# A long matmul chain issued ahead of a short reciprocal chain, and weight loads four times as large, in an attention and mixture-of-experts layer

## The chip, the cores and the metric

The kernel runs on one Trainium2 chip, on all eight of its NeuronCores, in one launch. Cores 2b and 2b+1 share batch element b: each computes 2048 of its 4096 query rows. No data goes between cores. The time is that of the slowest core, in microseconds (us) of device time.

## The reference

```python
x = L0_attn_hidden_states                       # (4, 4096, 1024)
x = x + layernorm(attn(layernorm(x)))           # 16 heads of 64, relative positions
x = x + layernorm(moe(layernorm(x)))            # 8 experts, top 2, no activation
...
idx = clip(pos[None, :] - pos[:, None], -20, 20) + 20
attn = softmax((q @ k.T + q . rel_k[idx]) / 8)
out = (attn @ v + attn . rel_v[idx]) @ Wo.T + bo
...
for e in range(8):                              # gates[:, e] is 0 for 6 of 8 experts
    y = y + gates[:, e:e+1] * ((xt @ w_in[e].T) @ w_out[e].T)
```

## The kernel before

Each core goes through ten phases with a barrier between them. Every engine has its own list of instructions, written out by hand and worked off in that order; engines meet at semaphores only. Two phases matter here.

**The attention phase (P4)** has 64 groups: 8 head pairs, 2 heads in each (`hh`), 4 query groups `g` of four query tiles (`qtl`, 128 queries each). A group starts with `fpm` (TensorE, L882: q times the 41 relative keys into `ps_mf`), which VectorE copies to `P_sb` (`fpe`, L892). From `P_sb` VectorE builds biases and a table that goes to HBM and back, skewed, as `C_sb`. Then for each query tile: scores of 2048 keys into `ps_s` (`fs0`, L994), `C_sb` added by VectorE (L1008), exp by ScalarE (L1036), scores of the other 2048 keys (`fs1`, L1055), exp (L1096), and a chain of small GpSimd and VectorE steps that makes row sums (`zg_sb`) and the 41 collected weights (`aev_sb`). The exponentials are transposed on TensorE in batches of eight tiles (L838) through two PSUM banks `ps_t` and copied by VectorE to `expT` (L850). The batches of one query tile are issued between the scores of the next one; those of the last tile of a group come behind the others, with nothing between.

Then comes the group's tail. TensorE's list has, in this order: the four last transpose batches; `fat` (L1356, transposes `aev_sb` into `ps_t`); `fzt_` (L1372, transposes `zg_sb` into `ps_mf`); `fzb` (L1388, spreads the reciprocals over 64 rows of `ps_mf`); `fav` (32 matmuls of v and `expT`, L1399, then 4 short ones of the relative values and `aet_sb`, L1405, all into `ps_w`); and the next group's `fpm`. VectorE's has: the last copies of `expT`; `faev` (`aet_sb`, L1365); `fze` (L1380); the reciprocal `fzr` (L1384); `fre` (copies the spread reciprocals, L1393); `fwe` (L1420, `w_sb` = `ps_w` times them); and the next group's `fpe`. `fpm` waits for `fre`, as both use `ps_mf`.

**The weight phase (P7)** multiplies the two weight matrices of each of the 8 experts. First the expert's `wout` comes in 8 loads `woch` (two buffers; read as float32, written as bf16, issued from GpSimd), and is transposed by TensorE (L1763) through half of PSUM into `woT`. Then, in two passes `dch` over 32 chunks `jc`, a chunk of `win` (128 x 512, `wsl`, four buffers) is loaded and multiplied in 8 matmuls of 512 columns (L1802) into the eight banks of `ps_m`, which VectorE copies out behind the pass (L1820). All loads are issued by GpSimd in program order, each when TensorE has freed its buffer: those of `wsl`, then the next expert's first two `woch`.

Of the kernel before, what the change touches and what calls it, by code (L numbers as in the profile page):

```python
# [7 lines left out]
BF16 = mybir.dt.bfloat16  # L8
# [4 lines left out]
S, SQ, E, H, HD = 4096, 2048, 1024, 16, 64  # L13
NEXP, HID = 8, 4096
# [155 lines left out]
def build(upto="full", debug=(), mini=False, cut=None):  # L170
    nc = bass.Bass("TRN2", target_bir_lowering=False)
    mk = MK(nc, upto, debug, mini, cut)
# [24 lines left out]
    with outer:  # L197
# [3 lines left out]
        def sb(st, name, p, f, dt):  # L201
            return st.enter_context(nc.sbuf_tensor(name, [p, f], dt))
# [117 lines left out]
        with sAB:  # L320
# [4 lines left out]
            with sA:  # L325
# [7 lines left out]
                with sW:  # L333
# [87 lines left out]
                    with sX:  # L421
# [9 lines left out]
                        with mk.phase("P2_ln1_qkv"):  # L431
# [6 lines left out]
                            for tc in range(8):  # L438
                                buf = tc % 2
# [320 lines left out]
                with sT:  # L760
# [29 lines left out]
                    with mk.phase("P4_attn"):  # L790
# [10 lines left out]
                        vp_free = [0, 0]  # L801
# [52 lines left out]
                        for hp in HPS:  # L854
# [13 lines left out]
                            for hh in HHS:  # L868
                                h = 2 * hp + hh
                                qb = 64 * hh  # L870
                                for g in GS:
# [475 lines left out]
                                        continue  # L1347
                                    emit_tr_batches(*pending_tr, 4, 0)
                                    pending_tr = None
                                    bank = tb % 2  # L1350
                                    tb += 1

# [40 lines left out]
                                        return v.tensor_copy(rzb_sb[0:64, :], ps_mf[0:64, 0:512])  # L1393
                                    d_re = mk.v(fre, wait=[("pe", pzb)])
                                    misc_free = d_re
                                    def fav(t, hh=hh, buf=buf):
                                        last = None
                                        for jt in range(32):
                                            last = t.matmul(  # L1399
                                                ps_w[0:64, 0:512],  # L1400
                                                vp_sb[:, buf * S + jt * 128 + 64 * hh: buf * S + jt * 128 + 64 * hh + 64],
                                                expT[:, jt * 512:(jt + 1) * 512],
                                                start=(jt == 0), stop=False)
                                        for qtl in range(4):
                                            last = t.matmul(  # L1405
                                                ps_w[0:64, qtl * 128:(qtl + 1) * 128],
                                                relv_sb[0:41, 0:64],
                                                aet_sb[0:41, qtl * 128:(qtl + 1) * 128],
                                                start=False, stop=(qtl == 3))
                                        return last  # L1410
                                    pav = mk.t(fav, wait=[("dve", max(pst_free[0], pst_free[1], d_aet)),
                                                          ("vp%d" % buf, vl),
                                                          ("dve", psw_free),
                                                          ("gs", mk.cnt["gs"])])
                                    vp_free[buf] = pav
                                    expT_free = pav
                                    aet_read_pe = pav

                                    def fwe(v, hh=hh, hp=hp, g=g):
# [152 lines left out]
        with s_late:  # L1572
# [158 lines left out]
            with s7:  # L1731
                woT = sb(s7, "woT", 128, 32 * E, BF16)
                woch = sb(s7, "woch", 128, 2 * HID, BF16)
                wsl = sb(s7, "wsl", 128, 4 * 512, BF16)
                m_ev = sb(s7, "m_ev", 128, 8 * 512, BF16)
                ps_m = psum(s7, "ps_m", 128, 4096, F32)
                psm_b = ps_m[:].bitcast(BF16)
# [1 line left out]
                with mk.phase("P7_mbuild"):  # L1739
# [6 lines left out]
                    for e in range(NEXP):  # L1746
# [35 lines left out]
                        woT_ready = tevs[-1]  # L1782

                        for dch in range(2):
                            for jc in range(32):
                                slot = jc % 4

                                def fwi(g, e=e, jc=jc, dch=dch, slot=slot):
                                    srcw = bass.AP(win_d.tensor,
                                                   e * HID * E + jc * 128 * E + dch * 512,  # L1790
                                                   [[E, 128], [1, 512]])
                                    return g.dma_start(  # L1792
                                        out=wsl[:, slot * 512:(slot + 1) * 512], in_=srcw)
                                gwi = mk.gd(fwi, wait=[("pe", wsl_free[slot])],
                                            sem="wi7%d" % slot)

                                def fmm(t, jc=jc, dch=dch, slot=slot):
                                    last = None
                                    for dq in range(4):
                                        for oh in range(2):  # L1800
                                            bank = dq * 2 + oh
                                            last = t.matmul(  # L1802
                                                ps_m[:, bank * 512:(bank + 1) * 512],
                                                wsl[:, slot * 512 + dq * 128: slot * 512 + (dq + 1) * 128],
                                                woT[:, jc * E + oh * 512: jc * E + (oh + 1) * 512],
                                                start=(jc == 0), stop=(jc == 31))
                                    return last
                                waits = [("wi7%d" % slot, gwi), ("dve", woT_ready)]
                                if jc == 0:
# [183 lines left out]
```

How the kernel before makes its waits and increments, by code:

```python
                    def body(eng, ops=ops):  # L103
                        for wl, fn, inc, inc_by in ops:
                            for (s, val) in wl:
                                eng.wait_ge(mk.semh[s], val)
                            ins = fn(eng)
                            if inc is not None:
                                assert ins is not None
                                ins.then_inc(mk.semh[inc], inc_by)
```

## Time and profile before

| what | us |
|---|---|
| median of 2 timed runs | 8901.07 |
| the two runs | 8863.27, 8938.86 |
| profiled execution, own time | 8761.5 |
| its span, slowest core | 8760.0 |
| spans of the eight cores | 8675.0 to 8760.0 |
| P4, attention (about) | 900 to 6370 |
| P7, weights (about) | 6668 to 8190 |
| P8, applying the weights (about) | 8200 to 8660 |

The profile shows one execution of the slowest core. Times are counted from its first instruction. Busy time is that of an engine's instructions, PE is TensorE, DVE VectorE, ACT ScalarE, POOL GpSimd and SP SyncE, whose queue issues DMAs. A row that ends in brackets tells how long the engine was idle before it and whose signal ended that. PEclk is the share of TensorE's full clock that was granted: 0.50 is 1.2 GHz and 1.00 is 2.4 GHz.

### The profile page before, as it was taken

How to read it: one execution, taken by the hardware profiler on the slowest of the kernel's cores; microseconds unless marked ns; L12 is line 12 of the kernel's file. 1: busy time of each engine (PE TensorE's matmuls, PEld its weight loads, DVE VectorE, ACT ScalarE, POOL GpSimd, SP SyncE). 2: the span in 40 equal slices, each digit the busy share in tenths (PEclk: the TensorE clock that was granted, in tenths of full speed). 3: DMA queues.
4: the chain of work that ended last, by engine and by line, in shares of the span. 5: the costliest groups of instructions: out<-in, count | busy, mean ns of one | idle time of the engine just before them, and what ended most of it. 6: DMA issues, size and time to landing. Idle time of an engine off the chain costs nothing. (4 is left out here: it accounts for less than half of the span.)

```text
span 8760.0 us, 81898 instructions; the slowest of 8 cores (8675.0 to 8760.0 us)
## 1 busy us (share of the span) xinstructions
PE 4781.2 (55%) x23981; PEld 2436.1 (28%) x24144; DVE 2691.8 (31%) x6173; ACT 1233.5 (14%) x1818; POOL 1129.6 (13%) x3534
## 2 busy tenths in 40 slices
PE   4662444444445454444444454544444777777895
PEld 2220222222222222222222222222222344444342
DVE  2223333333333333333333333333353111111244
ACT  0110212121211212121212122121200000000000
POOL 0004111111111111111111111111100221112100
PEclk7875555555555555555555555555576887788997
DMA  3111000000000100000000000000034666656212
GB/s 61 55 66 51 16 16 15 22 12 16 21 16 12 26 12 16 23 15 16 22 16 12 25 12 16 22 16 15 13 106 76 99 98 109 107 96 97 62 39 84
DMA packets 334317, 356.80 MB, mean 41 GB/s; under 512 B 137259, under 2 KB 301099, under 8 KB 323638
## 3 DMA queue, kind: packets, MB, share of 16 engines
q0 software_dynamic: 91552, 159.45, 11.2%
q1 hardware_dynamic: 242326, 192.10, 7.5%
q8 instruction: 202, 3.31, 0.2%
q14 instruction: 237, 1.94, 0.1%
HBM read 393.96 MB, written 100.10 MB: 56 GB/s over the span
## 5 line engine op out<-in xcount | busy, mean ns | idle before, releaser
L1055 PE MATMUL ps_s<-kp_sb,q_fm 64*128 64x512 bf16 x1024 | 476.5, 616 | 1931.2 <-ACT exp_sb L1036 1931.2
L838 PE MATMUL ps_t<-ident,exp_sb 128*128 128x128 bf16 x8192 | 961.2, 311 | 412.7 <-DVE expT L850 326.7
L1036 ACT ACTIVATE exp_sb<-ps_s,blf_sb 128x148 bf16<-128x148 f32 (+30 forms) x496 | 561.6, 1137 | 3755.5 <-DVE ps_s L1008 3641.8
L838 PEld LDWEIGHTS ps_t<-ident,exp_sb 128*128 128x128 bf16 x8192 | 830.9, 145 | 763.6 <-issue 763.6
L850 DVE COPY expT<-ps_t 128x1024 bf16<-128x1024 bf16 x1024 | 682.0, 687 | 1174.3 <-PE ps_t L838 1173.8
L1802 PE MATMUL ps_m<-woT,wsl 128*128 128x512 bf16 x4008 | 913.2, 388 | 89.8 <-DMA m_sc<-m_ev 57.3
L1055 PEld LDWEIGHTS ps_s<-kp_sb,q_fm 64*128 64x128 bf16 x1024 | 108.1, 123 | 2150.4 <-issue 2150.4
L1096 ACT ACTIVATE exp_sb<-ps_s,blf_sb 128x2048 bf16<-128x2048 f32 (+2 forms) x272 | 507.4, 1866 | 591.1 <-PE ps_s L1055 471.9
L1399 PE MATMUL ps_w<-expT,vp_sb 128*64 128x512 bf16 x2048 | 585.3, 457 | 0.0
L1802 PEld LDWEIGHTS ps_m<-woT,wsl 128*128 128x128 bf16 x4096 | 406.0, 100 | 595.1 <-issue 137.8
L994 PE MATMUL ps_s<-kp_sb,q_fm 64*128 64x512 bf16 x1024 | 423.2, 556 | 221.2 <-ACT exp_sb L1096 215.6
L1870 PE MATMUL ps_y<-M_sb,x_fm 128*128 128x512 bf16 x2007 | 442.6, 381 | 34.9 <-DMA M_sb<-m_sc 32.8
L1763 PE MATMUL ps_m<-ident,woch 128*128 128x128 bf16 x2048 | 238.6, 309 | 274.9 <-DMA woch<-wout 138.8
L1792 POOL DMA_DIRECT2D wsl<-win x512 | 270.7, 530 | 800.5 <-PE ps_m L1802 799.7
L1399 PEld LDWEIGHTS ps_w<-expT,vp_sb 128*64 128x64 bf16 x2048 | 262.2, 131 | 395.3 <-issue 258.1
L1820 DVE CAST m_ev<-ps_m 128x512 bf16<-128x512 f32 x128 | 78.0, 682 | 954.4 <-PE ps_m L1802 954.4
L1763 PEld LDWEIGHTS ps_m<-ident,woch 128*128 128x128 bf16 x2048 | 208.2, 143 | 306.7 <-issue 306.7
L938 POOL MEMSET T_sb<- 128x128 f32 x256 | 48.3, 204 | 1818.0 <-DMA ttab<-T_sb 1817.7
L1917 ACT ACT_TABLE_LOAD x1 | 1.3, 1283 | 1994.6 <-DVE st L1913 1994.6
L1882 DVE SCALAR_TENSOR_TENSOR y_sb<-ps_y,gates_sb,y_sb 128x512 f32<-128x512 f32 x256 | 192.3, 751 | 281.0 <-PE ps_y L1870 281.0
L1870 PEld LDWEIGHTS ps_y<-M_sb,x_fm 128*128 128x128 bf16 x2048 | 200.9, 98 | 276.6 <-issue 36.6
L1388 PE MATMUL ps_mf<-zrec_sb,ones_f 1*64 1x512 f32 x128 | 123.7, 1067 | 280.4 <-DVE zrec_sb L1384 280.4
(219 smaller groups left out, 4018.2 us busy)
## 6 DMA issues: line engine op xcount, KB each, us to landing
woch<-wout POOLq DMA_DIRECT2D x64, 1024.0 KB, 8.8
wsl<-win POOLq DMA_DIRECT2D x512, 128.0 KB, 3.0
ttab<-T_sb SPq DMA_DIRECT2D x256, 147.5 KB, 2.4
C_sb<-ttab SPq DMA_DIRECT2D x256, 84.0 KB, 2.0
xt<-x_local SPq DMA_DIRECT2D x8, 2048.0 KB, 8.8
x<-xnew_sc SPq DMA_DIRECT2D x32, 512.0 KB, 3.8
m_sc<-m_ev SPq DMA_DIRECT2D x128, 128.0 KB, 3.6
M_sb<-m_sc POOLq DMA_DIRECT2D x8, 2048.0 KB, 9.0
```

What stands on the lines that cost most here:

```text
L838: last = t.transpose(ps_t[:, bank * 1024 + j * 128: bank * 1024 + (j + 1) * 128], exp_sb[:, par * S + jt * 128: par * S + (jt + 1) * 128], ...
L850: return v.tensor_copy(dest, ps_t[:, bank * 1024: bank * 1024 + 1024])
L994: last = t.matmul(ps_s[:, n * 512:(n + 1) * 512], qsl, kp_sb[qb:qb + 64, buf * S + n * 512: buf * S + (n + 1) * 512], start=True, stop=True)
L1036: return s.activation(out=exp_sb[:, par * S + a0: par * S + a1], in_=ps_s[:, a0:a1], func=AF.Exp, bias=bias, scale=SCL, accum_out=sc_sb[:, ...
L1055: last = t.matmul(ps_s[:, n * 512:(n + 1) * 512], qsl, kp_sb[qb:qb + 64, buf * S + 2048 + n * 512: buf * S + 2048 + (n + 1) * 512], start= ...
L1096: return s.activation(out=exp_sb[:, par * S + 2048 + a0: par * S + 2048 + a1], in_=ps_s[:, a0:a1], func=AF.Exp, bias=bias, scale=SCL, accu ...
L1399: last = t.matmul(ps_w[0:64, 0:512], vp_sb[:, buf * S + jt * 128 + 64 * hh: buf * S + jt * 128 + 64 * hh + 64], expT[:, jt * 512:(jt + 1) ...
L1763: last = t.transpose(psm_b[:, o:o + 128], woch[:, wb * HID + jc * 128: wb * HID + (jc + 1) * 128], ident[:])
L1792: return g.dma_start(out=wsl[:, slot * 512:(slot + 1) * 512], in_=srcw)
L1802: last = t.matmul(ps_m[:, bank * 512:(bank + 1) * 512], wsl[:, slot * 512 + dq * 128: slot * 512 + (dq + 1) * 128], woT[:, jc * E + oh * 5 ...
L1870: last = t.matmul(ps_y[:, bank * 512:(bank + 1) * 512], x2_fm[:, dc * SQ + tt * 128: dc * SQ + (tt + 1) * 128], M_sb[:, mb * 8 * E + dc * ...
L1882: return v.scalar_tensor_tensor(out=y_sb[:, tt * E + oc * 512: tt * E + (oc + 1) * 512], in0=ps_y[:, bank * 512:(bank + 1) * 512], scalar= ...
```

## The change

In P4, `fav` is cut in two. The 32 matmuls of v and `expT` (`fav1`) go ahead of `fat`, directly behind the last transpose batches; they wait for both banks of `ps_t` to be copied. The four short matmuls with `aet_sb` (`fav2`) stay where `fav` was, and wait for `aet_sb`. The buffers of v and of `expT` count as free at the end of `fav1`. In P7, four chunks of `win` come in one DMA of 128 x 4 x 512 into one of two buffers of four chunks, instead of one chunk in each of four buffers; the matmuls are the same in the same order, but wait for a load once in 32 instead of once in 8.

```diff
                                     emit_tr_batches(*pending_tr, 4, 0)
                                     pending_tr = None
+                                    def fav1(t, hh=hh, buf=buf):
+                                        for jt in range(32):
+                                            last = t.matmul(
+                                                ps_w[0:64, 0:512],
+                                                vp_sb[...], expT[:, jt * 512:(jt + 1) * 512],
+                                                start=(jt == 0), stop=False)
+                                        return last
+                                    pav1 = mk.t(fav1, wait=[("dve", max(pst_free[0], pst_free[1])),
+                                                            ("vp%d" % buf, vl),
+                                                            ("dve", psw_free)])
+                                    vp_free[buf] = pav1
...
-                                        for jt in range(32):
-                                            last = t.matmul(ps_w[0:64, 0:512], vp_sb[...], expT[...], ...)
                                         for qtl in range(4):
                                             last = t.matmul(
                                                 ps_w[0:64, qtl * 128:(qtl + 1) * 128],
...
-                                    pav = mk.t(fav, wait=[("dve", max(pst_free[0], pst_free[1], d_aet)),
-                                                          ("vp%d" % buf, vl),
-                                                          ("dve", psw_free),
-                                                          ("gs", mk.cnt["gs"])])
-                                    expT_free = pav
+                                    pav = mk.t(fav2, wait=[("dve", d_aet),
+                                                           ("gs", mk.cnt["gs"])])
+                                    expT_free = pav1
...
-                wsl = sb(s7, "wsl", 128, 4 * 512, BF16)
+                wsl = sb(s7, "wsl", 128, 2 * 4 * 512, BF16)
...
-                            for jc in range(32):
-                                slot = jc % 4
+                            for jq in range(8):
+                                slot = jq % 2
...
-                                                   [[E, 128], [1, 512]])
+                                                   [[E, 128], [128 * E, 4], [1, 512]])
                                     return g.dma_start(
-                                        out=wsl[:, slot * 512:(slot + 1) * 512], in_=srcw)
+                                        out=wsl[:, slot * 2048:(slot + 1) * 2048], in_=srcw)
```

## Rows read from the trace of the kernel before

**Rows 1.** Busy time by stretch: us, each engine's busy time, PEclk, DMA share, GB/s.
```profile
900.00:6170.00 5270.00, 2550.01 (x12888) 1328.93 (x12886) 1741.08 (x4593) 1070.20 (x1473) 665.34 (x2763) 0.57 0.07 17
6200.00:8250.00 2050.00, 1372.84 (x7226) 725.11 (x7321) 472.88 (x822) 56.57 (x130) 342.45 (x668) 0.76 0.51 91
```

**Rows 2.** TensorE's waits in P4: us in total, times, longest.
```profile
PE ps_s L1055 <- ACT exp_sb L1036: 1844.1, 245, 13.6
PE ps_mf L1388 <- DVE zrec_sb L1384: 267.3, 61, 4.7
```

**Rows 3.** Timeline of TensorE, one group's tail: start, us, instruction, [idle before].
```profile
3005.42 1.86 PE L838 MATMUL ps_t<-ident,exp_sb 128*128 128x128 bf16 x16 [3.92 <-DVE expT L850]
3007.38 0.59 PE L1356 MATMUL ps_t<-ident,aev_sb 128*41 128x128 bf16 x4
...
3013.28 1.93 PE L1388 MATMUL ps_mf<-zrec_sb,ones_f 1*64 1x512 f32 x2 [4.38 <-DVE zrec_sb L1384]
3015.14 9.79 PE L1399 MATMUL ps_w<-expT,vp_sb 128*64 128x512 bf16 x32
3024.86 0.41 PE L1405 MATMUL ps_w<-aet_sb,relv_sb 41*64 41x128 bf16 x4
3025.20 0.27 PE L882 MATMUL ps_mf<-relkT,q_fm 64*128 64x41 bf16 x4
```

**Rows 4.** Timeline of VectorE in the same tail, and into the next group.
```profile
3007.39 0.69 DVE L850 COPY expT<-ps_t 128x1024 bf16<-128x1024 bf16 x1 [0.16 <-PE ps_t L838]
...
3009.79 3.34 DVE L1384 RECIPROCAL zrec_sb<-zrow_sb 1x512 f32<-1x512 f32 x1
3015.32 0.68 DVE L1393 COPY rzb_sb<-ps_mf 64x512 f32<-64x512 f32 x1 [2.19 <-PE ps_mf L1388]
3025.45 0.68 DVE L1420 TENSOR_TENSOR w_sb<-ps_w,rzb_sb 64x512 bf16<-64x512 f32 x1 [9.44 <-PE ps_w L1405]
3026.05 0.50 DVE L892 COPY P_sb<-ps_mf 128x41 f32<-128x41 f32 x4
...
3035.01 0.33 DVE L1008 TENSOR_TENSOR ps_s<-ps_s,C_sb 128x168 f32<-128x168 f32 x1
```

**Rows 5.** Busy time and PEclk (third last number of a row) of three short stretches.
```profile
3007.38:3009.00 1.62, 1.52 (x8) 0.67 (x8) 1.10 (x2) 0.00 (x0) 0.00 (x0) 0.50 0.00 0
...
3054.05:3062.10 8.05, 5.57 (x37) 3.67 (x36) 3.12 (x9) 2.06 (x2) 2.02 (x9) 0.50 0.01 1
3091.30:3092.80 1.50, 1.34 (x8) 0.67 (x8) 1.15 (x3) 0.00 (x0) 0.00 (x0) 0.66 0.00 0
```

**Rows 6.** The page's groups, for the 32 matmuls and the small loads.
```profile
L1399 PE MATMUL ps_w<-expT,vp_sb 128*64 128x512 bf16 x2048 | 585.3, 457 | 0.0
...
L1792 POOL DMA_DIRECT2D wsl<-win x512 | 270.7, 530 | 800.5 <-PE ps_m L1802 799.7
```

**Rows 7.** Timeline of TensorE in P7: first pass, end of the second, next expert.
```profile
6736.96 57.28 PE L1802 MATMUL ps_m<-woT,wsl 128*128 128x512 bf16 x250 [1.86 <-DVE woT L1778]
...
6855.90 3.61 PE L1802 MATMUL ps_m<-woT,wsl 128*128 128x512 bf16 x15 [0.42 <-DMA wsl<-win]
6865.35 1.86 PE L1763 MATMUL ps_m<-ident,woch 128*128 128x128 bf16 x16 [5.83 <-DMA woch<-wout]
```

**Rows 8.** TensorE's waits in P7.
```profile
PE ps_m L1763 <- DMA woch<-wout: 138.8, 46, 17.2
...
PE ps_m L1763 <- DVE m_ev L1820: 20.9, 4, 5.3
...
PE ps_m L1802 <- DMA wsl<-win: 7.0, 11, 1.3
```

**Rows 9.** DMA issues: count, KB written each, median us from issue to landing.
```profile
woch<-wout POOLq DMA_DIRECT2D x64, 1024.0 KB, 8.8
wsl<-win POOLq DMA_DIRECT2D x512, 128.0 KB, 3.0
```

**Rows 10.** GpSimd at the end of that second pass: the next expert's loads.
```profile
6853.09 1.07 POOL L1752 DMA_DIRECT2D woch<-wout  x2
```

More of the change, by code:

```diff
@@ L1349, in build @@
                                     pending_tr = None
+                                    def fav1(t, hh=hh, buf=buf):
+                                        last = None
+                                        for jt in range(32):
+                                            last = t.matmul(
+                                                ps_w[0:64, 0:512],
+                                                vp_sb[:, buf * S + jt * 128 + 64 * hh: buf * S + jt * 128 + 64 * hh + 64],
+                                                expT[:, jt * 512:(jt + 1) * 512],
+                                                start=(jt == 0), stop=False)
[4 more added lines that the diff above has]
+                                    vp_free[buf] = pav1
                                     bank = tb % 2
@@ L1395, in build, with fav2 @@
                                     misc_free = d_re
-                                    def fav(t, hh=hh, buf=buf):
+                                    def fav2(t):
                                         last = None
-                                        for jt in range(32):
[L1399 to L1403, printed above, removed]
                                         for qtl in range(4):
@@ L1410, in fav @@
                                         return last
-                                    pav = mk.t(fav, wait=[("dve", max(pst_free[0], pst_free[1], d_aet)),
-                                                          ("vp%d" % buf, vl),
-                                                          ("dve", psw_free),
-                                                          ("gs", mk.cnt["gs"])])
-                                    vp_free[buf] = pav
-                                    expT_free = pav
+                                    pav = mk.t(fav2, wait=[("dve", d_aet),
+                                                           ("gs", mk.cnt["gs"])])
+                                    expT_free = pav1
                                     aet_read_pe = pav
@@ L1784, in build, with fwi @@
                         for dch in range(2):
-                            for jc in range(32):
-                                slot = jc % 4
-                                def fwi(g, e=e, jc=jc, dch=dch, slot=slot):
+                            for jq in range(8):
+                                slot = jq % 2
+                                def fwi(g, e=e, jq=jq, dch=dch, slot=slot):
                                     srcw = bass.AP(win_d.tensor,
-                                                   e * HID * E + jc * 128 * E + dch * 512,
-                                                   [[E, 128], [1, 512]])
+                                                   e * HID * E + jq * 4 * 128 * E + dch * 512,
+                                                   [[E, 128], [128 * E, 4], [1, 512]])
@@ L1792, in fwi, with fmm @@
                                     return g.dma_start(
-                                        out=wsl[:, slot * 512:(slot + 1) * 512], in_=srcw)
+                                        out=wsl[:, slot * 2048:(slot + 1) * 2048], in_=srcw)
                                 gwi = mk.gd(fwi, wait=[("pe", wsl_free[slot])],
                                             sem="wi7%d" % slot)
-                                def fmm(t, jc=jc, dch=dch, slot=slot):
+                                def fmm(t, jq=jq, dch=dch, slot=slot):
@@ L1798, in fmm @@
                                     last = None
[L1799 to L1806, printed above, removed]
+                                    for j2 in range(4):
+                                        jc = jq * 4 + j2
+                                        for dq in range(4):
+                                            for oh in range(2):
+                                                bank = dq * 2 + oh
+                                                last = t.matmul(
+                                                    ps_m[:, bank * 512:(bank + 1) * 512],
+                                                    wsl[:, slot * 2048 + j2 * 512 + dq * 128: slot * 2048 + j2 * 512 + (dq + 1) * 128],
+                                                    woT[:, jc * E + oh * 512: jc * E + (oh + 1) * 512],
+                                                    start=(jc == 0), stop=(jc == 31))
@@ L1807, in fmm @@
                                     return last
                                 waits = [("wi7%d" % slot, gwi), ("dve", woT_ready)]
-                                if jc == 0:
+                                if jq == 0:
                                     waits.append(("dve", max(bank_free)))
```

## The prediction

> **What bounds the kernel now.** I read the stages first, then the waits of TensorE in the two stages that the change touches, then a single group of P4 and a single expert of P7 in order of time. The table of stages shows that P4 takes 5270 of 8760 us with TensorE busy for half of it at a mean PEclk of 0.57; P7 and its neighbours take 2050 us, with TensorE at two thirds and 0.76 [rows 1]. In P4 no engine is full: its 64 groups (P4 lasts from 900 to 6370, so 85 us each) are chains of short steps that hand over to one another. TensorE's largest wait is for ScalarE's exp at L1055, 1844 us; the wait for the reciprocals before `fzb` is 267 us [rows 2]. So what counts in P4 is the length of the chain from one group to the next, not the work of an engine.
>
> The tail of one group shows that chain [rows 3, 4]. The last transposes end at 3007.28, `fat` starts at 3007.38 without a wait, `fzb` at 3013.28 after 4.38 us idle, the 32 long matmuls at 3015.14, the 4 short ones at 3024.86, the next `fpm` at 3025.20. VectorE does `fwe` at 3025.45 and right behind it `fpe` at 3026.05; its table steps and the addition at 3035.01 follow from that, and the exp and the second scores from the addition. The tail is in series: 5.90 us from `fat` to `fzb`, then 9.72 us from the first long matmul to `fav2`.
>
> **P4, step by step.** The change swaps the order of the two pieces in TensorE's list; it doesn't lay one beside the other. The 4.38 us in which TensorE waits belong to the chain `fat`, `fzt_`, `fze`, reciprocal, `fzb`, and that chain starts with two TensorE steps which now stand behind the 32 matmuls. While `fav1` runs, VectorE has nothing to do; when it ends, the same wait comes. `fat` had no wait of its own that `fav1` could cover: GpSimd's and VectorE's chain was over before the last transposes, since VectorE's copies stand behind that chain in its list.
>
> With the times of rows 3 and 4, counted from `fat`'s old start at 3007.38:
>
> - `fav1` waits for the last copy to `expT`, which `fat` didn't. It ends at 3007.39 + 0.69 = 3008.08; a hand-over takes 0.15 (the reciprocal ends at 3013.13, `fzb` starts at 3013.28). `fav1` starts at 3008.23, 0.85 late.
> - It takes 9.72 as before, so `fat` starts at 3017.95.
> - From `fat` to `fzb` were 5.90. `fat` and `fzt_` ran at PEclk 0.50, 1.52 us of work; in another group, where PEclk rose over them to a mean of 0.66, that was 1.34 [rows 5]. Behind `fav1` the clock is at its upper level. I take 0.2 off (bounds 0 and half of 1.52, 0.76): `fzb` at 3023.65.
> - `fre` started 2.04 after `fzb` and takes 0.68: 3025.69 to 3026.37. It used to be hidden below the long matmuls, and so was `fzb` for VectorE; now both are on the path. `fav2` (0.41) is done by then.
> - `fwe` follows 0.1 later (3026.47), `fpe` 0.60 behind its start as before: 3027.07, against 3026.05.
>
> That is +1.02 us a group, 64 groups: **+65 us**, with bounds from 0.46 (the full 0.76 off) to 1.22 (nothing off), +30 to +78. The freeing of `vp_sb` and `expT` a little earlier is worth nothing: the next load into that v buffer and the next transposes come far later.
>
> The length of `fav1` hangs on the clock. The mean of the 64 is 585.3 / 64 = 9.15 us [rows 6]. A stretch at the upper level shows what it could be: 256 matmuls in 57.28 us, 0.224 each [rows 7], so 7.16 for 32. Today `fav` starts at 1.2 GHz, after 4.38 us of rest and `fzb`, and gets to 2.4 GHz on the way. Now only 0.95 us of rest lies between the transposes and it. That could bring the rise forward, but I cost it at nothing: in the middle of a group TensorE works 5.57 of 8.05 us on transposes and scores at PEclk 0.50 throughout [rows 5]. Transposes can lift the clock, though: it rose to a mean of 0.66 over `fat` and `fzt_` behind a transpose batch [rows 5]. The Trainium skill (TensorE: Matmul & The Clock Gate, Part 4: PE-mode transpose) says that a transpose doesn't count as work for the clock the way a matmul does. By that rule the sum is as it stands; this trace agrees in the 8.05 us stretch and not in the other.
>
> **P7, step by step.** Per pass, 32 DMAs become 8. GpSimd's part shrinks from 512 x 0.53 = 271 us [rows 6], but GpSimd isn't on the path. Nor was the load: TensorE waited for `wsl` 7.0 us in all, in 11 places [rows 8], and the first pass ran its 256 matmuls without a break [rows 7]. So at most 7 us are to be had there. The next expert's first `woch` are issued when the last `wsl` load is. That was one chunk after chunk 27, 4 chunks before the end; now it is 8 chunks before the end, 8 x 8 x 0.216 = 6.9 us earlier. TensorE waited 5.83 us there for the load [rows 7], but the transposes also need the banks copied out, up to 5.3 us [rows 8]. Gain: about 0.5 for each of 7 experts, less where the banks were last already; I take 2.
>
> What it risks: a buffer's load must now land while the other buffer's 32 matmuls run, 6.9 us (0.216 each), where three chunks, 5.2 us, stood against a load of 3.0 [rows 9]. How long do four chunks take? 512 KB lie between 128 KB in 3.0 us and 1024 KB in 8.8: 3.0 + 3/7 x 5.8 = 5.5; with 0.15 to 0.4 for a longer issue and pieces as short as those of `wsl`, 5.9. With 0.25 for the two hand-overs that leaves about 0.7 us. Estimates: one load in ten is late by 1 us, 128 loads, +12; the last load of each expert has two `woch` (1.07 us of issue [rows 10]) right behind it on the same engines, where today TensorE already waited 0.42 [rows 7], +1.5 each, +12. Less 7 and 2: **+15 us**. Lower bound -9. Upper bound: the load takes the 8.8 of `woch`. Then three loads in each of 16 passes are late by 8.8 + 0.25 - 6.9 = 2.15 (every second one; its partner gets the slack): +103.
>
> The Trainium skill (DMA: Bandwidth & Descriptors, Anatomy of one DMA) gives a fit of 2.0 us plus bytes over 436 GB/s. As an estimate that is 4.4 us for the 1.05 MB read, no late load, and P7 at -9. The rows give more, and the sum goes by them.
>
> **Sum.** 65 + 15 = +80 on the profiled execution's 8760 us (8761.5 with what lies around it), so 0.9%. The timed runs lie 1.2 to 2.0% above that execution and 0.9% apart; I put the same 80 us on their median: 8901 + 80 = **8981 us**.
>
> **The rivals.**
>
> *The reciprocal chain runs beside the long matmuls.* Then the 4.38 us wait is filled, 64 x 4.38 = 280 us less, and with `fre` still out +65 - 280 + 15 = -200: 8701, more than 2% faster. For it speaks the size of that wait. Against it: `fat` and `fzt_` stand behind `fav1` in the same list. TensorE would have to take matmuls out of order; none of its rows is out of the program's order. The Trainium skill (TensorE: Matmul & The Clock Gate, Part 2) says that only weight loads are pulled ahead and that matmuls stay in order; by that rule this rival is worth nothing. Chance 0.03.
>
> *The clock rises early.* `fav1` comes 0.95 us behind the transposes and runs wholly at 2.4 GHz: 7.16 for 9.15, 64 x 1.99 = -127; -47 in all, 8854. For it speaks 0.66 over `fat` and `fzt_`, against it the stretch at 0.50 [rows 5]. Chance 0.08.
>
> *The hand-over isn't the path.* The next group's start waits for something else, such as the table's way through HBM, and takes up the 1.02 us. Then +15: 8916. But `fpe` starts directly behind `fwe` [rows 4], and all table steps hang on it. Chance 0.10.
>
> *P7 runs dry.* Two buffers are too few for the larger load. At the 8.8 us of `woch` that is +103, with the ends of the experts +12 and P4's upper +78: 9094, 2.2% slower. It decides from a load of 6.7 us on; beyond 2% only from about 8.5 us. Against it: half the bytes of `woch`. Chance 0.06.
>
> The forecast has what is left, 0.73. Its own range is 8901 + 30 - 9 = 8922 to 8901 + 78 + 60 = 9039 (60: loads of 7.9 us).
>
> **Chances.** The time before was taken twice, 38 us either side of the median. With this and most of the clock rival, the range is 8870 to 9070; left out are the first rival and the worst of the last. A change of 2% (178 us) is about what a measurement of this kernel can tell from none. Faster by more: the first rival, 0.03. Slower by more: the last, and a little for both sums being at their upper ends, 0.08. Within 2%: 0.89.
>
> **What would show it.** Right: L1356 and L1372 behind L1399, with the 4.4 us wait before L1388 still there; 32 matmuls at about 9.15 us; VectorE idle for as long; L1420 directly behind L1393; P4 longer by 30 to 80 us. L1802 waits for `wsl` by 10 to 40 us, mostly once per expert at the last load; a `wsl` load lands in 5.5 to 6.5 us. Wrong: the wait before L1388 gone, the mean of the long matmuls off by more than 0.5 us, or `wsl` loads over 7 us.

## The result, and the profile after

The changed kernel takes 8959.86 us (median of 11 runs) against 8876.85 us for the kernel before (10 runs), 83 us or 0.9% more. In some executions the cores of one half of the chip run at a lower clock than the others and the whole takes some per cent longer; over the executions without that the ratio is 1.0147, with a 95% interval from 1.0079 to 1.0216. So it is slower, as forecast. By the ratio that is somewhat more than the 0.9% of the sum, which the interval holds; whether it is under 2% can't be told from it. The profiled execution's slowest span went from 8760.0 to 8821.7 us.

Single executions on one core scatter by tens of us, so here and below the phases are taken on all eight cores and averaged. P4 runs from the first `fpm` to the end of the last `fwe`, P7 from the first transpose of `woch` to the last matmul with `wsl`.

| mean of eight cores, us | before | after | difference |
|---|---|---|---|
| P4 | 5477.9 | 5528.7 | +50.8 |
| P7 | 1503.7 | 1525.9 | +22.2 |
| whole span | 8723.5 | 8796.7 | +73.2 |

The sum had +65 and +15. In groups, P4 is looked at between marks on VectorE's and ScalarE's rows: from the start of `fwe` to that of the first addition of `C_sb` (the hand-over), from the first to the last exp (the exps' stretch), and from the end of the last transposes to the start of `fwe` (the tail). The tail of one group in TensorE's timeline after the change, beside [rows 3]:

```profile
3008.14 1.86 PE L838 MATMUL ps_t<-ident,exp_sb 128*128 128x128 bf16 x16 [3.94 <-DVE expT L850]
3011.21 9.33 PE L1353 MATMUL ps_w<-expT,vp_sb 128*64 128x512 bf16 x32 [1.20 <-DVE expT L850]
3020.38 0.39 PE L1369 MATMUL ps_t<-ident,aev_sb 128*41 128x128 bf16 x4
3020.69 0.60 PE L1385 MATMUL ps_mf<-ident_f,zg_sb 128*1 128x128 f32 x4
3025.67 1.57 PE L1401 MATMUL ps_mf<-zrec_sb,ones_f 1*64 1x512 f32 x2 [4.38 <-DVE zrec_sb L1397]
3027.16 0.63 PE L1412 MATMUL ps_w<-aet_sb,relv_sb 41*64 41x128 bf16 x4
3028.17 0.29 PE L882 MATMUL ps_mf<-relkT,q_fm 64*128 64x41 bf16 x4 [0.37 <-DVE rzb_sb L1406]
```

And VectorE's, beside [rows 4]:

```profile
3010.11 0.69 DVE L850 COPY expT<-ps_t 128x1024 bf16<-128x1024 bf16 x1 [0.16 <-PE ps_t L838]
3020.87 0.42 DVE L1378 COPY aet_sb<-ps_t 41x512 bf16<-41x512 bf16 x1 [10.07 <-PE ps_t L1369]
...
3022.18 3.34 DVE L1397 RECIPROCAL zrec_sb<-zrow_sb 1x512 f32<-1x512 f32 x1
3027.34 0.68 DVE L1406 COPY rzb_sb<-ps_mf 64x512 f32<-64x512 f32 x1 [1.82 <-PE ps_mf L1401]
3028.13 0.68 DVE L1424 TENSOR_TENSOR w_sb<-ps_w,rzb_sb 64x512 bf16<-64x512 f32 x1
3028.74 0.50 DVE L892 COPY P_sb<-ps_mf 128x41 f32<-128x41 f32 x4
```

The order is new, the waits are the old ones. VectorE rests 10.07 us under the long matmuls, then does the whole chain, and TensorE waits the same 4.38 us for it. TensorE's waits over the whole run show it in all 64 groups, and name the two new ones, of `fav1` for the last copy and of `fpm` for `fre` (us in total, times, longest):

```profile
PE ps_mf L1401 <- DVE zrec_sb L1397: 280.3, 64, 4.7
PE ps_w L1353 <- DVE expT L850: 61.6, 64, 1.2
PE ps_mf L882 <- DVE rzb_sb L1406: 23.5, 63, 0.4
```

The first of these was as long in the kernel before: 280.4 us in 64 places. [rows 2] has less because its window ends at 6170, ahead of the last groups.

The clock in that tail, beside [rows 5]: busy times, and PEclk as the third last number of a row, over `fav1`, over `fat` and `fzt_`, and over `fzb`:

```profile
3011.21:3020.40 9.19, 9.19 (x33) 4.24 (x34) 0.00 (x0) 0.00 (x0) 0.00 (x0) 0.75 0.01 2
3020.40:3021.30 0.90, 0.89 (x9) 0.44 (x7) 0.42 (x1) 0.00 (x0) 0.00 (x0) 1.00 0.00 0
3025.67:3027.20 1.53, 1.53 (x3) 0.19 (x4) 0.00 (x0) 0.00 (x0) 0.00 (x0) 0.62 0.00 0
```

In P7, TensorE's waits on the slowest core, beside [rows 8]:

```profile
PE ps_m L1767 <- DMA woch<-wout: 104.2, 35, 17.6
PE ps_m L1808 <- DMA m_sc<-m_ev: 90.9, 8, 11.6
PE ps_m L1767 <- DVE m_ev L1826: 36.4, 7, 5.2
PE ps_m L1808 <- DMA wsl<-win: 8.9, 9, 2.0
```

The DMA issues, beside [rows 9]:

```profile
wsl<-win POOLq DMA_DIRECT2D x128, 512.0 KB, 5.4
```

The buffers didn't run dry: 8.9 us of waits for `wsl`, where 7.0 were before. What grew is a wait that the prediction hadn't looked at. At the start of a second pass TensorE waits until the eight writes `m_sc` of the first have landed; that took 57.3 us in 8 places before and takes 90.9 now, each on the slowest core. Over the eight cores the mean went from 57.7 to 85.7 us, to 90 or 91 on the four even-numbered cores and 79 to 82 on the others. Before:

```profile
PE ps_m L1802 <- DMA m_sc<-m_ev: 57.3, 8, 8.4
```

```profile
6801.11 54.37 PE L1802 MATMUL ps_m<-woT,wsl 128*128 128x512 bf16 x236 [6.87 <-DMA m_sc<-m_ev]
```

```profile
6795.12 4.49 SPq L1828 DMA_DIRECT2D m_sc<-m_ev  x8
```

After the change, one such place in order of time: TensorE, then GpSimd's last loads before it, then VectorE's copies and SyncE's issue of the writes.

```profile
6839.46 29.10 PE L1808 MATMUL ps_m<-woT,wsl 128*128 128x512 bf16 x126 [11.51 <-DMA m_sc<-m_ev]
```

```profile
6821.58 0.74 POOL L1796 DMA_DIRECT2D wsl<-win  x1 [6.16 <-PE ps_m L1808]
6828.49 0.74 POOL L1796 DMA_DIRECT2D wsl<-win  x1 [6.16 <-PE ps_m L1808]
```

```profile
6828.05 4.88 DVE L1826 CAST m_ev<-ps_m 128x512 bf16<-128x512 f32 x8 [56.95 <-PE ps_m L1808]
```

```profile
6828.83 6.59 SPq L1834 DMA_DIRECT2D m_sc<-m_ev  x8
```

The pass ends at about 6828. That frees a buffer, GpSimd issues 512 KB at 6828.49, and 0.34 us later the writes start, on the core's same 16 DMA engines. Such a write, at the end of a first pass, lands 5.6 us after its issue, where it was 2.6 us before (means of 64 writes on each of eight cores).

### The profile page after: what moved, and what is told of

Its sections match the earlier page's. It is cut to its first block and busy times, and to the rows that moved or that the text cites. A ratio compares the mean times of both kernels' runs of the same rounds, so it can differ in the third digit from the quotient of the medians.

```text
span 8821.7 us, 80742 instructions; the slowest of 8 cores (8774.9 to 8821.7 us)
## 1 busy us (share of the span) xinstructions
PE 4804.5 (54%) x23981; PEld 2446.2 (28%) x24144; DVE 2691.7 (31%) x6173; ACT 1234.1 (14%) x1818; POOL 959.1 (11%) x3150
## 5 line engine op out<-in xcount | busy, mean ns | idle before, releaser
L1055 PE MATMUL ps_s<-kp_sb,q_fm 64*128 64x512 bf16 x1024 | 476.4, 616 | 1873.1 <-ACT exp_sb L1036 1873.1
L1808 PE MATMUL ps_m<-woT,wsl 128*128 128x512 bf16 x4008 | 912.7, 388 | 125.5 <-DMA m_sc<-m_ev 90.9
L994 PE MATMUL ps_s<-kp_sb,q_fm 64*128 64x512 bf16 x1024 | 476.8, 616 | 220.9 <-ACT exp_sb L1096 215.6
L1300 DVE SCALAR_TENSOR_TENSOR aev_sb<-sc_sb,m_sb 128x1 bf16<-128x1 f32 x256 | 56.8, 222 | 650.8 <-POOL sc_sb L1295 620.4
L1782 DVE COPY woT<-ps_m 128x2048 bf16<-128x2048 bf16 x128 | 156.8, 1225 | 321.7 <-PE ps_m L1767 321.7
```

What stands on the lines that cost most here:

```text
L994: last = t.matmul(ps_s[:, n * 512:(n + 1) * 512], qsl, kp_sb[qb:qb + 64, buf * S + n * 512: buf * S + (n + 1) * 512], start=True, stop=True)
L1055: last = t.matmul(ps_s[:, n * 512:(n + 1) * 512], qsl, kp_sb[qb:qb + 64, buf * S + 2048 + n * 512: buf * S + 2048 + (n + 1) * 512], start= ...
L1782: return v.tensor_copy(dest, psm_b[:, (jh % 2) * 2048:(jh % 2) * 2048 + 2048])
L1808: last = t.matmul(ps_m[:, bank * 512:(bank + 1) * 512], wsl[:, slot * 2048 + j2 * 512 + dq * 128: slot * 2048 + j2 * 512 + (dq + 1) * 128] ...
```

## The experiments

**Each part alone.** The kernel with P4's change and the old P7, which is the first part of the diff without the lines from `wsl` on:

```diff
+                                    pav1 = mk.t(fav1, wait=[...])        # as in the change
                                 wsl = sb(s7, "wsl", 128, 4 * 512, BF16)  # as before
```

> The change in P4 alone; P7 is that of before. P4 is taken from the start of the first fpm to the end of the last fwe, as a mean over the eight cores (5478 us before, 5529 us after the whole change). Theory: P4's loss comes from the reordered tail alone, so P4 is 5500 to 5545 us and P7 stays at 1504 us (1497 to 1512 before). The time from the end of a group's last transposes to fwe is 17.87 us as after the whole change, 0.3 more than before. Rival, that the loss in P4 of 0.79 us a group is chance of this one execution beyond the 0.31 us that the tail shows: P4 is 5478 + 64 x 0.31 = 5498 us. Rival, that the two parts act on one another: P7 at 1520 us or more here.

Measured: P4 5531.5 us, P7 1504.7. The tail is 17.85 us, against 17.56 before. The first theory holds, and the parts don't act on one another.

The kernel with P7's change and the old P4:

```diff
                                     pav = mk.t(fav, wait=[...])          # as before
+                wsl = sb(s7, "wsl", 128, 2 * 4 * 512, BF16)              # as in the change
```

> The change in P7 alone; P4 is that of before. P7 is taken from the first transpose of woch to the end of the last L1802 matmul, mean over the eight cores. Theory: P7 is 1520 to 1532 us (1504 before, 1526 after the whole change); TensorE's wait for m_sc at the start of each second pass is about 91 us in 8 places (57 before), since one 512 KB load is in flight with the eight writes; the wait for wsl stays under 15 us. P4 is 5460 to 5500 us. Rival, that the two buffers run dry: a wait for wsl of 20 us or more.

Measured: P4 5488.3 us; P7 1533.6 as a mean, 1523.5 as the median of the cores, since two neighbouring cores had 1563 and 1567. On the slowest core the waits of P7 are these:

```profile
PE ps_m L1804 <- DMA m_sc<-m_ev: 79.7, 8, 10.1
PE ps_m L1804 <- DMA wsl<-win: 11.9, 7, 2.2
```

The mean wait for `m_sc` over the eight cores is 85.0 us (57.7 before). The same kernel again, unedited, because of the two slower cores:

> The change in P7 alone once more, as two cores of the first look had slower matmuls in P7 (1563 and 1567 us against 1521 to 1526 on the other six). Theory, that those two were disturbed and the rest is the change's effect: P7 is 1520 to 1530 us as the median of the cores, the wait for m_sc 80 to 91 us, and P4 5465 to 5500 us with 48.4 to 48.65 us of exps a group. Rival, that the large loads slow the matmuls themselves: again two or more cores at 1550 us or more.

Measured: 1526 to 1538 us on all eight, mean 1532.5, with 85.2 us for `m_sc`, 8.5 for `wsl`; P4 5491.9. No core is above 1550, so the large loads don't slow matmuls. The median came out 2 us above the band. The two slower cores of the first execution had a mean granted clock of 0.78 over P7, the other six 0.80. Two neighbouring cores 57 and 72 us longer in P7 than the other six come back in two further kernels below, one of them with small loads, again at a lower granted clock there (0.76 to 0.78 against 0.80 to 0.81); so that belongs to the execution. Why the clock was lower isn't known.

**Size or depth of the loads.** In P7 of before:

```diff
-                wsl = sb(s7, "wsl", 128, 4 * 512, BF16)
+                wsl = sb(s7, "wsl", 128, 8 * 512, BF16)
-                                slot = jc % 4
+                                slot = jc % 8
```

> P4 of before; P7 with eight buffers of one chunk each, so that as much is loaded ahead as after the change, but in loads of 128 KB. Theory A, the size of the load does it: the load in flight at the end of a pass is small, so the wait for m_sc is 55 to 65 us as before, and P7 is 1490 to 1505 us. Theory B, the depth does it (as many bytes lie ahead of the eight writes whatever their number of DMAs): the wait for m_sc is 80 to 95 us and P7 about 1520 us. Both: the wait for wsl is near 0, and that for woch is shorter than before, as the next expert's first loads are issued 8 chunks before the end (104 us after the change, about 121 to 139 before).

Measured: P7 1498.1 us; on the slowest core

```profile
PE ps_m L1763 <- DMA woch<-wout: 121.4, 42, 17.0
PE ps_m L1802 <- DMA m_sc<-m_ev: 56.2, 8, 7.2
```

and none for `wsl`. Theory A holds: as much ahead in small loads leaves the writes alone. The wait for `woch` didn't get clearly shorter (mean of the cores 103.3, before 104.3; 95.3 after the change; the wait for the very first load, 16 us, lies ahead of P7 and is left out of all three), so that half of the expectation failed.

**Which load holds up the writes.** The whole change, with one load held back:

```diff
+                                hold = []
+                                if jq == 1 and dch == 1:
+                                    hold = [("ms7%d" % bb_, mev_free[bb_]) for bb_ in range(8)]
-                                gwi = mk.gd(fwi, wait=[("pe", wsl_free[slot])],
+                                gwi = mk.gd(fwi, wait=[("pe", wsl_free[slot])] + hold,
```

> The whole change, but in each second pass of P7 the load of the second buffer waits until the eight m_sc writes of the first pass have landed. Theory, that the 512 KB load issued at the end of the first pass holds up the writes: TensorE's wait for m_sc is back at 55 to 65 us in 8 places (91 after the change, 57 before). The held load is then issued when the second pass starts, 6.9 us before it is needed, and takes 5.4 us, so the wait for wsl stays under 20 us; P7 is 1493 to 1505 us. Rival, that the writes are slow for another reason (the first buffer's load, or less time between the passes): the wait for m_sc stays at 80 us or more and P7 at 1520 us or more.

The waits on its slowest core:

```profile
PE ps_m L1811 <- DMA m_sc<-m_ev: 55.9, 8, 7.2
...
PE ps_m L1811 <- DMA wsl<-win: 5.8, 5, 2.0
```

Measured: the wait for `m_sc` is back (mean 56.5 us), that for `wsl` 5.8. P7 is 1517.3 as a mean, above the band, because two neighbouring cores had 1569 and 1574; the other six had 1491 to 1505, as before the change. The writes land in 1.7 us on the mean of the cores (5.6 with the load not held, 2.5 with the eight small buffers). So the load issued at the end of the pass is what holds up the writes, and without it P7 is as short as before.

**The long matmuls in the other gap.** P4 with `fav1` behind `fzt_`, ahead of `fzb`, and P7 of before (the cut is against the change's P4):

```diff
+                                    pat = ... fat ...
+                                    pzt = ... fzt_ ...
                                     pav1 = mk.t(fav1, wait=[("dve", max(pst_free[0], pst_free[1])), ...])
-                                    pat = ... fat ...
-                                    pzt = ... fzt_ ...
                                     pzb = mk.t(fzb, wait=[("dve", d_zr)])
```

> P4 with the 32 matmuls (fav1) issued between fzt and fzb, not ahead of fat; P7 of before. VectorE then makes the reciprocals while TensorE works. Theory, that after the change nothing lay beside the long matmuls because fat and fzt stood behind them: TensorE's wait for the reciprocals (280 us in 64 places) is gone; from the end of the last transposes to fwe are 0.1 + 1.5 + 9.2 + 1.0 to 1.9 for fzb + 0.8 = 12.6 to 13.6 us against 17.55 before, so P4 is 5478 - 64 x (4.0 to 4.9) = 5160 to 5225 us and the whole 3 to 3.6% faster than before. Rival, that the hand-over of the groups is bound by something else (the tables' way through HBM, scalar work): the wait is gone but P4 stays above 5400 us.

TensorE and then VectorE in one tail:

```profile
2989.24 1.86 PE L838 MATMUL ps_t<-ident,exp_sb 128*128 128x128 bf16 x16 [4.28 <-DVE expT L850]
2991.19 0.59 PE L1356 MATMUL ps_t<-ident,aev_sb 128*41 128x128 bf16 x4
2991.71 1.01 PE L1372 MATMUL ps_mf<-ident_f,zg_sb 128*1 128x128 f32 x4
2992.65 8.08 PE L1381 MATMUL ps_w<-expT,vp_sb 128*64 128x512 bf16 x32
3000.66 1.07 PE L1401 MATMUL ps_mf<-zrec_sb,ones_f 1*64 1x512 f32 x2
```

```profile
2993.61 3.34 DVE L1397 RECIPROCAL zrec_sb<-zrow_sb 1x512 f32<-1x512 f32 x1
3001.83 0.68 DVE L1406 COPY rzb_sb<-ps_mf 64x512 f32<-64x512 f32 x1 [4.88 <-PE ps_mf L1401]
```

Measured: 8365.42 us against 8769.07, ratio 0.9532 (0.9500 to 0.9565). P4 is 5062.0 us, 416 less. The tail is 11.09 us instead of 17.56, and 64 x 6.47 = 414 accounts for all of it. The wait for the reciprocals is gone, as expected; the gain is larger than expected, because the long matmuls took 7.66 us instead of 9.18 and `fzb` half its time. That opened the next question.

**What made the long matmuls shorter.** With P7 of before, `fav1` between `fat` and `fzt_`, against the change:

```diff
-                                    pav1 = mk.t(fav1, ...)
                                     pat = mk.t(fat, ...)
+                                    pav1 = mk.t(fav1, ...)
                                     pzt = mk.t(fzt_, ...)
```

> P4 with fav1 one step later than in the change: transposes, fat, fav1, fzt, fzb, fav2; P7 of before. The reciprocal chain is as uncovered as in the change, but TensorE rests 0.35 us instead of 0.96 us between transposes and long matmuls. Theory, that the rest ahead of the long matmuls decides when the clock rises: they take 7.6 to 8.4 us (9.17 after the change and before it, 7.66 with fav1 behind fzt, where there was no rest); from the last transposes to fwe it is 15.6 to 16.6 us (17.87 after the change), and P4 is 5400 to 5465 us. Rival, that it is fzt, in float32, whose work lifts the clock ahead of the matmuls, or that the rest makes no difference: 9.0 to 9.3 us, 17.2 to 17.5 us, and P4 at 5490 us or more. The wait for the reciprocals stays at 4.4 us a group under both.

TensorE in one tail:

```profile
3027.62 1.87 PE L838 MATMUL ps_t<-ident,exp_sb 128*128 128x128 bf16 x16 [3.91 <-DVE expT L850]
3029.57 0.59 PE L1356 MATMUL ps_t<-ident,aev_sb 128*41 128x128 bf16 x4
3030.53 8.69 PE L1367 MATMUL ps_w<-expT,vp_sb 128*64 128x512 bf16 x32 [0.37 <-DVE expT L850]
3039.15 0.60 PE L1385 MATMUL ps_mf<-ident_f,zg_sb 128*1 128x128 f32 x4
3044.12 1.93 PE L1401 MATMUL ps_mf<-zrec_sb,ones_f 1*64 1x512 f32 x2 [4.38 <-DVE zrec_sb L1397]
```

Measured: the long matmuls take 8.16 us, P4 is 5444.5 us, the tail 16.85 (0.25 above its band). The matmuls start 0.96 us behind the last transpose batch, as in the change, but `fat` now fills most of that, and the rest right ahead of them is 0.28 us on the mean (0.37 in the group shown). They are 1 us shorter for it, and `fzt_`, behind them here, can't be the reason. But two things changed at once: there is less rest, and there is more work ahead. No run changes one without the other, so it stays open which of them counts. This kernel is also faster in P4 than before (5478), though its reciprocals are as uncovered as in the change.

**The next link of the chain.** As in the kernel with `fav1` behind `fzt_`, and the next group's start moved under the long matmuls:

```diff
+                                    ppm = emit_pm(*order[at])        # next fpm, into ps_s, ahead of fat
...
                                     d_zr = mk.v(fzr, wait=[("dve", d_ze)])
+                                    emit_pe(ppm)                     # its copy to P_sb
+                                    emit_tables(*order[at], 0)       # first tile's table, its two DMAs
...
                                             sm = mk.v(fba, ...)
+                                        if qtl < 3:
+                                            emit_tables(hp, hh, g, qtl + 1)
```

> P4 as with fav1 behind fzt, and with the next group's relative-key scores (fpm, now into ps_s) issued ahead of fat, their copy and the first tile's table steps behind the reciprocal on VectorE, under the long matmuls; the tables of the other three tiles follow one by one behind the additions of C_sb. P7 of before. Theory, that the hand-over between groups (9.7 us from fwe to the first addition of C_sb) is a serial chain that fits beside the long matmuls: that distance is 2 to 4 us, bound by the table's two DMAs; P4 is 5062 - 64 x (5.5 to 7.5) = 4580 to 4710 us, the whole 9 to 11% faster than before. Rival, that the table steps moved into the tiles delay the row-sum chain there by as much: the distance shrinks but the stretch of the exps grows from 48.5 to 52 us or more, and P4 stays above 4800 us.

VectorE in one hand-over between groups:

```profile
3032.48 0.44 DVE L878 COPY P_sb<-ps_s 128x41 f32<-128x41 f32 x4
...
3037.07 0.68 DVE L1427 COPY rzb_sb<-ps_mf 64x512 f32<-64x512 f32 x1 [1.99 <-PE ps_mf L1422]
3037.86 0.69 DVE L1445 TENSOR_TENSOR w_sb<-ps_w,rzb_sb 64x512 bf16<-64x512 f32 x1
3039.16 0.34 DVE L1022 TENSOR_TENSOR ps_s<-ps_s,C_sb 128x168 f32<-128x168 f32 x1 [0.62 <-DMA C_sb<-ttab]
```

Measured: 7880.24 and 7959.23 us in the two executions that can be compared as in the result, against 8735.60 to 8785.75 in four of the kernel before. P4, taken from the first `fpe` as the first `fpm` isn't set apart here, is 4614.5 us (5061.6 without the move). The hand-over is 2.31 us instead of 9.69 (about 8 in the first group of each head pair, which waits for k, and 1.5 to 1.8 in the others), and the exps' stretch is 48.56, unchanged; the theory holds and the rival falls.

The tables ahead and the eight small buffers in one kernel:

```diff
-                wsl = sb(s7, "wsl", 128, 4 * 512, BF16)
+                wsl = sb(s7, "wsl", 128, 8 * 512, BF16)
```

> P4 with the tables ahead (4615 us from first fpe to last fwe) and P7 with eight buffers of one chunk (1498 us against 1504 before). Theory, that the two are independent, as P4 and P7 have a barrier between them: P4 is 4600 to 4630 us, P7 1492 to 1502 us, the profiled span 7840 to 7890 us and the ratio to before 0.90 to 0.915; TensorE's wait for wsl is near 0 and that for m_sc 55 to 60 us. Rival, that the gain of 6 us in P7 was chance of one execution: P7 at 1503 us or more.

Measured: 7869.87 and 7908.48 us against 8772.38 to 8878.78, compared in the same way; P4 4609.2; P7 1490 to 1495 us on six cores and 1546 and 1553 on two, mean 1506.4; the slowest span 7906.6. The six speak for the theory, the mean doesn't. On its slowest core it showed the wait that the tables ahead had uncovered (us in total, times, longest):

```profile
PE ps_s L1007 <- DMA kp_sb<-k_bf: 65.5, 8, 22.6
```

So the loads of k and v were moved as well:

```diff
+                                    if (hh, g) == (HHS[-1], GS[-1]) and hp != HPS[-1]:
+                                        nxt = emit_loads(HPS[HPS.index(hp) + 1])
```

> As e7_both, but the k and v of a head pair are loaded at the start of the last group of the pair before, not at its own start. In the kernel with the tables ahead TensorE waits 84 us in 8 places for k (5.6 us in the kernel before), since the time that hid this load was the one taken out. Theory: that wait falls to under 15 us (the first load only), P4 from 4609 to 4530 to 4560 us, and the ratio to before to about 0.89 to 0.905. Rival, that two 1 MB loads ahead of the tables' DMAs on the same queue make the tables late by as much, once per head pair: P4 stays at 4590 us or more.

The wait for k on the slowest core:

```profile
PE ps_s L1016 <- DMA kp_sb<-k_bf: 21.8, 1, 21.8
```

Measured: medians of 7866.82 us against 8784.69, estimated ratio 0.8979 (0.8915 to 0.9043): the fastest kernel of this study. P7 is 1494.0 us on the mean, 1491 to 1498 on all eight cores. But P4 is 4601.5, only 8 us less, above the 4530 to 4560 of the theory. The wait for k went, and the exps' stretch grew from 48.49 to 48.98 us a group, 31 us in all. All of that lies in the last group of each head pair, where the loads now are: 54.0 us there instead of 49.8, and none longer by more than 0.2 in the other seven. In these groups the table's write to HBM lands in 3.1 us instead of 2.1, and VectorE idles 8.2 us instead of 4.0 ahead of the steps that read `dg_sb`. So it is the rival's case for the most part: the loads get in the way of the small DMAs.

## Why the prediction was right

**What was right.** The time, 8959.86 us, lies in the range of 8870 to 9070, and the rise of 83 us is close to the +80 of the sum. How close is luck: behind it stand errors that cancel, in P4 and in P7.

**P4's step.** That the reordering would put nothing beside the long matmuls was the core of the argument, and it is shown from both sides: after the change the wait is there in all 64 groups, and with `fav1` one place further on it is gone and P4 416 us shorter. The tail's cost was +1.02 us a group in the sum; measured over all groups of all cores it is +0.31 (17.56 to 17.87). By terms:

| from, to | sum, us | after, mean |
|---|---|---|
| end of transposes to `fav1` | 0.95 | 0.96 |
| `fav1` | as before | 9.17 (before 9.18) |
| `fat` to `fzb` | 5.70 | 5.30 |
| `fzb` to `fre` | 2.04 | 1.82 |
| `fre` to `fwe` | 0.78 | 0.79 |

The term mis-sized is the clock behind `fav1`. I took 0.2 off for `fat` and `fzt_` where the bound was 0.76; it was 0.60, near the bound, since both run wholly at 2.4 GHz (0.90 us of work at PEclk 1.00 instead of 1.52 at 0.50 in [rows 5]). And I took `fzb` at its old length; in about half of the groups (253 of 512 on the eight cores) it begins before the clock has fallen again, 4.4 us after TensorE's last work, and over all groups it is shorter by 0.22 on average. The last 0.1 us is that `fat` starts 9.00 us behind the first long matmul, where `fav2` started 9.12 behind it.

**P4 beyond the tail.** 64 x 0.31 = 20 us, but P4 grew by 51 (by 46 against the mean of the four executions with P4 of before, which have 5472 to 5492 us; the three with `fav1` ahead of `fat` have 5529 to 5537). The rest lies between `fwe` and the last exp: in those three the first addition comes 9.82 to 9.89 us behind `fwe` and the exps' stretch is 48.75 to 48.82; in the four 9.66 to 9.75 and 48.39 to 48.61. That is some 0.4 us a group. VectorE waits 3.98 us a group for `dg_sb` instead of 3.66, and in the hand-over 0.92 instead of 0.79 for GpSimd's reset of `T_sb`, which waits for the table's write; such a write lands in 2.38 us instead of 2.31. The clock is hardly the reason: with `fav1` between `fat` and `fzt_` the next group's first scores are as slow as after the change (they end 2.04 us behind `fwe`, 0.88 before), and the first addition comes at 9.74. Nothing in the sum has this, and no run here shows why these DMAs land later. So the total of +51 lies in the forecast's range by two errors, -45 on the tail and +30 here, and it stays open what the second is.

**The clock rival** didn't happen: `fav1` took what `fav` had. But the reason that I gave, that transposes hardly count, doesn't hold up. With 0.96 us of rest ahead, with `fat` in it and 0.28 us of rest, and with `fat` and `fzt_` directly ahead and none, the long matmuls took 9.17, 8.16 and 7.66 us; the clock rose 4.3, 2.2 and 1.2 us behind the first of them, on the mean of all groups. `fat` and `fzt_` are transposes, so transposes directly ahead do count, as work or as the absence of rest. That rest alone doesn't decide it is seen in the kernel before, where `fzb` stands directly ahead of the long matmuls, behind 4.38 us of rest, and the clock rises after 4.3 us too. What tells the low stretch of [rows 5] from the one at 0.66 isn't shown. The Trainium skill (TensorE: Matmul & The Clock Gate, Part 4: PE-mode transpose) has transposes not count as busy as matmuls do; by that rule those ahead wouldn't shorten the long matmuls, and the last two of the three disagree.

**P7's step.** The sign was right and the size near, +22 for +15, but that is luck: the terms were wrong one by one. The load landed in 5.4 us, where I had 5.9 (the range of rows gave 5.5), just under the 5.5 to 6.5 that I had named as a sign, and the waits for `wsl` stayed at 8.9 us instead of 7 + 24, under the 10 to 40 of the other sign. What I missed is the wait for `m_sc`: the step named the `woch` loads behind the last `wsl` load as its rivals on the DMA engines, and not the eight writes at the end of each first pass, though their wait, 57 us, was the second largest DMA wait of P7. Mean over the cores: +28 there, -9 for `woch`, where the sum had -2, +1 for `wsl`, and +2 for the copies ahead of the next expert's transposes. The small loads in eight buffers and the held load each bring the 28 us back. The Trainium skill (DMA: Bandwidth & Descriptors, Bandwidth) advises transfers of 1 MiB and more. No run here measures the rate by size; a load of 128 KB was hidden already, and the larger one only cost the writes beside it, 28 us.

**Smaller errors.** They change no conclusion. In P7 one working is wrong on paper: the next expert's loads are issued 4 chunks earlier, so the 6.9 us are 4 x 8 x 0.216, not 8 x 8 x 0.216. The table of stages puts P4 at 5270 us because its window ends at 6170; over all 64 groups it is 5478 on the mean of the cores. The stretch that the prediction took for the upper level (0.224 us a matmul) has a mean PEclk of 0.96; after the change 32 matmuls in P7 take 6.91 us from one load's issue to the next, 0.216 each, which is what the prediction used for P7.

**The rivals.** The first (reciprocals beside the long matmuls) is what the moved `fav1` does, not the change. That the hand-over isn't the path is refuted by the tables ahead: 7.4 us less there gave 447 us less P4. P7 didn't run dry.

## What to carry to other kernels

Moving a long piece of work ahead of a chain fills a wait only if the chain has been started first: look for the last step of the engine itself on which the other engine's chain hangs, and put the long work directly behind that one, not ahead of it. When a load is made larger, ask which transfers start at the moment when its buffer comes free, above all those that someone waits for. And when a wait is taken out, read the waits again, since the loads that lay under it come to light. A forecast that comes true in its total is still to be checked term by term: here both parts were near for reasons that the sum didn't have.

## What the runs showed of the hardware

- What stands directly ahead of a matmul stream changes how early the clock rises. With 0.96 us of rest between transposes and 32 matmuls of 512 columns these took 9.17 us on the mean, with four more transposes and 0.28 us of rest in that place 8.16, with eight more transposes and no rest 7.66. Rest and work ahead weren't varied apart.
- After such a stream and 0.9 us of transposes, the clock was still at 2.4 GHz 4.4 us later in about half of the groups (253 of 512).
- A load of 512 KB in four pieces per partition took GpSimd 0.74 us to issue (0.53 for one of 128 KB) and landed in 5.4 us (3.0).
- Eight writes of 128 KB, the first issued 0.34 us behind such a load, landed in 5.6 us instead of 2.6 and kept TensorE waiting 10.7 us instead of 7.2, 28 us over 8 places on the mean of the cores.
- Two loads of 1 MB at the start of a group made the small table writes of that group land in 3.1 us instead of 2.1, and the group 4.2 us longer.
